# An encoder layer and a second network: four elements in flight instead of three

## The diff under test

- The second network (ffn1, ffn2, router) runs two turns behind the attention instead of one, so four elements are in flight; the loop has one turn more.
- The transposes of the next element's first norm move out of attention, behind lin1, an element earlier. The projections of q, k, v of element i + 1 start with the attention of element i; lin2 is spread over the attention.
- GpSimd, not VectorE, inverts the sums and scales the values, for 15 of 16 groups, and adds the bias of the values; ScalarE copies the projected values from PSUM.
- The additions and statistics of norms 2 and 3 move from the attention to the stretch behind it. VectorE takes over the output of norm 1 and most of norm 2 from GpSimd.
- The gain of norm 1 is multiplied into lin1's weights, its shift goes into lin1's and lin2's biases; the residual's gain is applied by GpSimd later, in attention.
- ScalarE makes six of eight high parts for ffn2, in place of VectorE.
- The exponentials have 12 slots instead of 8; lin1 uses six PSUM banks instead of four.

The diff, cut to its core (the bodies' orders; waits are left out with their helpers):

```diff
-    ES = 8
+    ES = 12
-        FFN1_BANKS = (SB[2], SB[3], QL, PV)
+        LIN1_BANKS = (QL, SB[0], PV, SB[1], SB[2], SB[3], QL, PV)
...
-        LN_AT = {
-            33: ("add", 2, 0), 34: ("stats", 2, 0), 35: ("aggr", 2, 0), 37: ("add", 2, 1),
-            39: ("stats", 2, 1), 42: ("aggr", 2, 1), 44: ("stats", 3, 0), 45: ("aggr", 3, 0),
-            50: ("stats", 3, 1), 51: ("aggr", 3, 1)}
+            (0, 0, "F", 2), (0, 1, "F", 3), (1, 0, "Q", 2), (1, 1, "Q", 3), (2, 0, "F", 4), (2, 1, "F", 5),
...
+            (13, 0, "F", 14), (14, 0, "R", 0), (14, 1, "F", 15))}
+        SPLIT_AT = (0, 2, 4, 6, 9, 11)
+        FIRST = (("F", 0), ("F", 1), ("Q", 0), ("Q", 1))
...
-            return i + 1 < B, 0 <= i < B, i >= 1
+            return i + 1 < B, 0 <= i < B, 1 <= i <= B, i >= 2      # nxt, cur, prv, old
...
 # TensorE behind the attention
+                if old:
+                    ffn1(0)
+                    ffn1(1)
+                if cur:
+                    add_pv(G - 1)
+                if old:
+                    for k in range(2, FT):
+                        ffn1(k)
+                    for k in range(4):
+                        ffn2(k)
...
+                if cur:
+                    out_project(0)
+                    out_project(1)
+                if old:
+                    ffn2(4)
+                    ffn2(5)
+                    ffn2(6)
+                if cur:
+                    y1_transposes(0)
+                if old:
+                    ffn2(7)
+                if cur:
+                    y1_transposes(1)
+                for k in range(FT):
+                    if cur:
+                        lin1(k)
+                    if has_after(i) and k in (4, 6):
+                        n = k // 2 - 2
+                        x_transposes(i + 2, n, (s_o, 4 * o + 2 * n + 2) if old else (s_atlo, 2 * (i + 2)))
...
 # VectorE behind the attention
+                if prv:
+                    add_lin2(0)
+                    add_lin2(1)
+                    stats2(0)
+                    stats2(1)
+                if old:
+                    router_weights()
+                if prv:
+                    affine(2, m, 0, z, 2, s_ga)
+                    affine(2, m, 1, z, 2, s_ga)
+                    scale2(0)
+                    scale2(1)
+                if old:
+                    ffn2_lo(0)
+                if prv:
+                    stats3(0)
+                if old:
+                    ffn2_lo(1)
+                if prv:
+                    stats3(1)
+                if old:
+                    for k in (2, 3):
+                        ffn2_hi(k)
+                        ffn2_lo(k)
+                if cur:
+                    attention_split()
...
+                if cur:
+                    add_attention(0)
+                    add_attention(1)
+                    norm1(0)
+                if old:
+                    ffn2_lo(7)
+                if cur:
+                    norm1(1)
...
 # GpSimd in the attention
+                def scale_v(gr):
+                    half, sc, par, h0 = head_of(gr, 0)
+                    pool.wait_ge(s_exp, T * i + 4 * gr + 4)
+                    pool.tensor_tensor(rZ[:, gr % 2, :], Z[:, gr, :], minus_c[:], ALU.pow).then_inc(s_rz, 1)
...
+                    pool.tensor_tensor(vpad[:, gr % 2, par, :, par * HD:(par + 1) * HD], v[:, sc, h0:h0 + 7:2, :],
+                                       rZ[:, gr % 2, :].unsqueeze(2).to_broadcast([P, 4, HD]),
+                                       ALU.mult).then_inc(s_vpad, 1)
...
+                for gr in range(G):
+                    if prv and gr in SPLIT_AT:
+                        lin2_split(2 + SPLIT_AT.index(gr))
+                    if old and gr in (5, 7):
+                        copy_x1((gr - 5) // 2)
+                    if prv and gr in (1, 3):
+                        gain_y1((gr - 1) // 2)
+                    if cur and gr < G - 1:
+                        scale_v(gr)
```

More of the change, by code:

```diff
@@ L119, in build @@
         s_w = sem("weights_loaded")
-        s_wl = [sem(f"late_weights_loaded{n}") for n in range(4)]
+        s_wl = [sem(f"late_weights_loaded{n}") for n in range(8)]
         s_lhi = sem("late_weights_hi")
-        s_w1 = sem("w1_split")
         s_llo = sem("late_weights_lo")
@@ L161, in build @@
         s_r2 = sem("lin2_residual_added")
-        s_ga = [sem(f"gain{n}_applied") for n in range(2)]
-        s_ya = [sem(n) for n in ("affine1_done", "x1_shifted")]
+        s_ga = sem("gain2_applied")
+        s_yg = sem("y1_gain_applied")
+        s_wg = sem("w1_gain_applied")
+        s_bp = sem("lin1_shift_projected")
+        s_bl = sem("lin1_bias_ready")
+        s_y1 = sem("y1_ready")
+        s_xs = sem("x_shifted")
+        s_xc = sem("x1_copied")
         s_x1 = sem("x1_ready")
@@ L189, in build, with post, tile2, qkhl @@
         s_l1g = sem("lin1_gelu")
+        def post(n):
+            return E[:, n, :]
+        def tile2(k):
+            return E[:, 4 + k, :]
+        def qkhl(job, part):
+            return aT[:, part, job % 2, :]
+        def raw_v(i, pr):
+            return E[:, 10 + pr, :] if isinstance(i, int) and i == -1 else g[:, pr, :]
+        def qk_bank(i, job):
+            return SB[job] if isinstance(i, int) and i == -1 else QL
+        def v_bank(i, pr):
+            return PV if isinstance(i, int) and i == -1 and pr == 1 else QL
+        def hs2(k, part):
+            return hs[:, k % 2, part, :] if k % 4 < 2 else nT[:, part, k % 2, :]
         def flat(t):
@@ L434, in scores @@
                     if t < 4:
-                        reached(pe, s_l1g, 8 * i - 3 + t)
+                        reached(pe, s_l1g, 8 * m + (2, 4, 5, 6)[t])
+                        if t == 0 and isinstance(i, int) and i == 0:
+                            pe.wait_ge(s_qklo, 4)
+                            pe.wait_ge(s_bl, 1)
                     else:
@@ new lines, in project_v, with lin2 @@
+                def project_v(n):
+                    if n == 0 and cur:
+                        pe.wait_ge(s_qklo, 4 * (i + 2))
+                    elif n == 2 and cur:
+                        pe.wait_ge(s_vc, 2 * (i + 1) + 1)
+                    mm = token_major(v_bank(i, n // 2)[:, (n % 2) * D:(n % 2 + 1) * D], xT, n, Wv)
+                    if n % 2 == 1:
+                        mm.then_inc(s_vp, 1)
+                def lin2(n):
+                    k, pr = n // 2, n % 2
+                    if pr == 0:
+                        pe.wait_ge(s_f2lo, 8 * m + k + 1)
+                    if k == 0 and nxt:
+                        pe.wait_ge(s_atlo, 2 * (i + 2))
+                    elif k == 0:
+                        pe.wait_ge(s_o, 4 * (i - 3) + 2 * pr + 2)
+                    mm = from_slot(k, pr, W2, 0, lin2_slot)
+                    if pr == 1:
+                        mm.then_inc(s_f2, 1)
@@ L507, in other, with router @@
+                def router():
+                    pe.wait_ge(s_ntlo, 2 * (o + 1))
+                    for n in range(CH):
+                        dst = QL[:, 2 * n * NE:2 * (n + 1) * NE].rearrange("p (r e) -> p r e", r=2)
                         for kt in range(KT):
@@ L518, in body @@
                         scores(t)
-                if isinstance(i, int) and i == 1:
-                    pe.wait_ge(s_llo, 3)
-                other("F", 0)
-                other("F", 1)
-                other("F", 2)
-                for gr in range(G + 1):
+                for kind, n in FIRST:
+                    other(kind, n)
+                for gr in range(G):
                     for j in range(4):
@@ L552, in ffn2, with out_project @@
-                    from_slot(k, 0, F2, 1)
-                    from_slot(k, 1, F2, 1).then_inc(s_n2, 1)
+                    pe.wait_ge(s_n2lo, 8 * o + k + 1)
+                    for pr in range(2):
+                        if k == 0 and prv:
+                            pe.wait_ge(s_r2, 2 * m + pr + 1)
+                        elif k == 0:
+                            pe.wait_ge(s_o, 4 * o)
+                        mm = from_slot(k, pr, F2, 1, hs2)
+                    mm.then_inc(s_n2, 1)
+                def out_project(pr):
+                    if pr == 0:
+                        pe.wait_ge(s_plo, 2 * (i + 1))
+                        if old:
+                            pe.wait_ge(s_rc, 10 * o + 1)
+                        else:
+                            pe.wait_ge(s_vc, 2 * (i + 2))
+                    for c in range(2):
+                        mm = token_major(O_BANKS[pr][:, c * D:(c + 1) * D], aT, 2 * pr + c, Wo)
+                    mm.then_inc(s_op, 1)
@@ new lines, in project_shift @@
+                def project_shift():
+                    pe.wait_ge(s_qklo, 4)
+                    for n in range(2):
+                        pe.wait_ge(s_wl[1 + n], 16)
+                    for k in range(FT):
+                        for kt in range(KT):
```

(143 more changed lines are left out.)

758 lines of the change are left out of this document (390 added, 368 removed), and 10 rows, old and new, of the table PLACES.

## The program it belongs to

```python
a = layernorm(x)                                   # norm 0, no gain or shift
q, k, v = a @ in_proj_w.T + in_proj_b
s = einsum('bthd,bshd->bhts', q, k) / sqrt(16)
post = einsum('bhts,bshd->bthd', softmax(s, axis=-2), v)   # softmax over the queries t
y = layernorm(a + gelu(post) / sqrt(512) @ out_w.T + out_b) * ln1_g + ln1_b     # norm 1
y = layernorm(y + gelu(y @ lin1_w.T + lin1_b) @ lin2_w.T + lin2_b) * ln2_g + ln2_b  # norm 2
x = x + y
n = layernorm(x)                                   # norm 3
p = softmax(n @ router_w); w = top2(p) / sum(top2(p))
x = x + (gelu(n @ w1 + b1) @ w2 + b2) * sum(w)     # "second network"
```

## The kernel as it stood

| what | us |
|---|---|
| time, median of 3 runs (3473.8 to 3479.26) | 3475.15 |
| the profiled execution's own time | 3475.99 |
| its span in the trace | 3474.2 |
| TensorE matmul busy (92%) | 3209.4 |
| VectorE busy (77%) | 2682.8 |
| ScalarE busy (64%) | 2219.6 |
| GpSimd busy (47%) | 1638.7 |

### Profiler output for the unedited kernel

One profiled execution on the slowest core, in us unless ns is written; L12 is line 12 of the kernel. 1 busy time (PEld: TensorE's weight loads), 2 busy tenths in 40 slices (PEclk: granted clock), 3 DMA queues, 4 the chain that ended last, 5 costly groups with the idle time before them and its releaser, 6 DMA issues. The chain is left out here.

```text
span 3474.2 us, 66665 instructions
## 1 busy us (share of the span) xinstructions
PE 3209.4 (92%) x19200; PEld 2260.1 (65%) x19200; DVE 2682.8 (77%) x5811; ACT 2219.6 (64%) x5184; POOL 1638.7 (47%) x2094
## 2 busy tenths in 40 slices
PE   5799999999999999999999999999999999999997
PEld 2566667666667666667666677666676666676656
DVE  5578787778777788877788877787877787777872
ACT  3556766667766667766667666667666677666672
POOL 4344454444454444545444544444544444544443
PEclk9899999999999999999999999999999999999998
DMA  5333322333322333222333223333223333223300
GB/s 161 85 92 86 91 70 58 91 91 85 91 58 67 88 90 85 82 58 79 91 85 91 74 59 85 91 85 91 68 60 91 91 85 89 56 72 86 86 19 19
DMA packets 170655, 276.30 MB, mean 80 GB/s; under 512 B 13668, under 2 KB 62952, under 8 KB 169960
## 3 DMA queue, kind: packets, MB, share of 16 engines
q1 hardware_dynamic: 170472, 274.61, 29.5%
HBM read 173.89 MB, written 100.66 MB: 79 GB/s over the span
## 5 line engine op out<-in xcount | busy, mean ns | idle before, releaser
L766 DVE TENSOR_REDUCE negmax<-score 128x1 f32<-128x512 f32 x2048 | 1328.7, 680 | 392.6 <-PE score L438 388.0
L643 ACT ACTIVATE E<-score,negmax 128x512 f32<-128x512 f32 x2048 | 1391.0, 687 | 285.1 <-DVE negmax L766 179.7
L438 PE MATMUL score<-qst,kst 128*128 128x512 f32 x2048 | 841.6, 445 | 69.4 <-ACT E L643 58.6
L438 PEld LDWEIGHTS score<-qst,kst 128*128 128x128 f32 x2048 | 374.8, 188 | 576.9 <-ACT E L643 417.3
L949 POOL TENSOR_SCALAR veps<-mv 128x2 f32<-128x2 f32 (+1 forms) x224 | 67.6, 302 | 1244.7 <-DVE mv L733 1238.8
L450 PE MATMUL pv<-E,vpad 128*32 128x512 f32 x4096 | 552.8, 612 | 54.4 <-DVE vpad L782 50.5
L417 PE MATMUL bl<-F,hs 128*128 128x256 f32 x3072 | 413.3, 282 | 48.6 <-DVE hs L863 48.6
L417 PE MATMUL bl<-W,hs 128*128 128x256 f32 x3072 | 442.0, 281 | 2.7 <-POOL hs L1003 2.6
L417 PEld LDWEIGHTS bl<-W,hs 128*128 128x128 f32 x3072 | 423.1, 188 | 29.6 <-POOL hs L1003 5.0
L417 PEld LDWEIGHTS bl<-F,hs 128*128 128x128 f32 x3072 | 388.6, 188 | 79.8 <-DVE hs L863 68.8
L643 ACT ACTIVATION_READ_ACCUMULATOR E<-score,negmax 128x1 f32 x2048 | 409.4, 200 | 0.0
(11 more groups left out here) (106 smaller groups left out, 4114.6 us busy)
## 6 DMA issues: line engine op xcount, KB each, us to landing
qst<-q_scratch SPq DMA_DIRECT2D x256, 256.0 KB, 5.2
kst<-k_scratch SPq DMA_DIRECT2D x256, 256.0 KB, 4.1
k_scratch<-qkhl SPq DMA_DIRECT2D x192, 256.0 KB
q_scratch<-qkhl SPq DMA_DIRECT2D x128, 256.0 KB
xa<-in_x SPq DMA_DIRECT2D x32, 512.0 KB, 3.4
x<-in_x SPq DMA_DIRECT2D x32, 512.0 KB, 3.3
out<-x SPq DMA_DIRECT2D x64, 256.0 KB, 2.2
E<-in_f SPq DMA_DIRECT2D x2, 1024.0 KB, 9.0
```

The source lines that it names most:

```text
L438: pe.matmul(SB[j][:], kst[:, par, j, sc * P:(sc + 1) * P], qst[:, 4 * half + j, :], start=True, stop=True).then_inc(s_score, 1)
L643: act.activation(E[:, t % ES, :], SB[t % 4][:], ACT.Exp, bias=negmax[:, t:t + 1], accum_out=Z[:, t // 4, t % 4:t % 4 + 1]).then_inc(s_exp, 1)
L766: dve.tensor_reduce(negmax[:, t:t + 1], SB[t % 4][:], AX.X, ALU.max, negate=True).then_inc(s_max, 1)
```

## Measured

New time over old: 0.9462, so faster.

The changed kernel takes 3289.43 us (median of 4 runs, 3288.58 to 3290.39) against 3476.74 us of the kernel before on the same chip: a ratio of 0.9462, 95% interval 0.9445 to 0.9478.

What follows compares the result with a forecast made beforehand. VectorE was taken to limit attention, and TensorE's work of about 99 us to floor the pass. The sum was 105 + 84 + 30 x 102 + 42 + 83 = 3374 us; predicted 3375 us, range 3310 to 3455.

Steps and rivals of the forecast that it cites:

- VectorE as the limit in attention: In attention: from 1754 to 1790 us VectorE is busy for 35.4 of 36 us while TensorE is at 32.6.
- 4 to 5 us there: In attention: time expected back per pass once VectorE loses work and TensorE sets the pace.
- 1 to 2 us behind attention: Behind attention: time expected back per pass, as VectorE gets norm steps but loses six of eight casts, 3.7 us per element.
- The fear that VectorE's chain behind attention would hold TensorE up by 5 us: Between attentions: VectorE's norms ahead of the splits delay TensorE by 5 us or more; pass 106 us, 3494 us; slower 0.14.
- a pass of 102 us: Steady pass: predicted to fall from 105.0 to 102 us, counted for 30 full passes.
- TensorE's busy time of about 99 us per pass as a floor: Steady pass: TensorE's work stays, about 99 us; only some 6 us of idle time can be won by order.
- the end of the first attention where 105 were forecast: Start of the kernel: 105 us taken up to the first attention's end.
- the pass without a second network where 84 were: The one pass lacking the second network: 25 us less work in all, estimated at 84 us.
- behind the last attention where 42 + 83 = 125 were: End of the kernel: a drain growing from 74 to about 83 us, with some 42 us before it.
- Moving the scaling of the values to GpSimd: In attention: takes 212.7 us in all, 6.6 us per element, off VectorE; GpSimd has room.

## Review

### Why the prediction was wrong in size

**The main cause of the gain: VectorE's work in attention.** The kernel went from 3476.74 to 3289.43 us. Its steady pass, the time from one element to the next, went from 104.96 to 98.77 us: 4.9 us of this came off attention (an element's first exponential to its last) and 1.3 us off the stretch behind it. In the kernel before, VectorE was busy for 54.8 of 60.1 us of attention and the maxima came late. Taking VectorE time away alone, by maxima over 272 instead of 512 columns and with nothing else of the change, brought that kernel to 3347.17 us and its attention to 56.3 us. Shorter maxima also shorten the way from one score tile to its exponential, so the opposite was run as well, with no maximum changed. Putting 15 idle maxima of 1.045 us back into the changed kernel's attention, whose own maxima kept their mean of 685 ns, brought VectorE's busy time there from 43.9 to 56.2 us and the attention from 55.2 to 59.2 us, in a turn ahead of the loop's first jump back, at full clock, with TensorE's new order, GpSimd's scaling and 12 slots all kept. So the same cause is shown from both sides.

**What the forecast had right.** It named VectorE as the limit in attention and gave 4 to 5 us there; 4.9 us came. It gave 1 to 2 us behind attention, where VectorE gives up six of eight casts; 1.3 us came. The trace shows TensorE's waits for VectorE's splits of the second network at 48.6 us before and none after, and a new wait of 26.8 us for a split of lin1's input; that part was not tried by itself. The fear that VectorE's chain behind attention would hold TensorE up by 5 us did not come true: in the steady pass TensorE waits there for 0.9 us of 43.5.

**The step that failed: a pass of 102 us.** The forecast's own parts, 4 to 5 us in attention and 1 to 2 us behind it, are 5 to 7 us off 105.0 and give 98 to 100 us. It wrote 102, as if half of that were lost again, and names no step that loses it, so why it did is not known. The pass came to 99.05 us on average over the 30 full ones and 98.77 us when steady. The one bound that the forecast gives, TensorE's busy time of about 99 us per pass as a floor, does not lead to 102 either, and it was not quite a floor: TensorE's busy time per pass itself fell from 99.05 to 97.32 us, for the same columns (615 matmuls are counted in the place of 606, since the change makes two tiles of lin1's product in halves). Busy time, as the profile counts it, runs from a matmul's start to a modelled end, and time in which matmuls overlap counts once. The score tiles' matmuls, the same 2048 in both kernels, show it (busy time, then mean ns of one):

```profile
L438 PE MATMUL score<-qst,kst 128*128 128x512 f32 x2048 | 841.6, 445 | 69.4 <-ACT E L643 58.6
L508 PE MATMUL score<-qst,kst 128*128 128x512 f32 x2048 | 784.9, 432 | 22.3 <-ACT E L788 14.7
```

2048 times 445 ns are 911 us, 70 us more than their busy time before; 2048 times 432 ns are 885 us, 100 us more after. Where they wait less for ScalarE, they overlap more. The Trainium skill warns of this measure, in "Trainium Kernel Development and Optimization", section Performance Expectations: "matmul busy time (the `TensorMatrix` row) is a bad metric for how close a kernel is to roofline, because matmuls are pipelined"; it names MFU, the share of the peak arithmetic rate, and the busy share of weight loads as the good ones. The trace agrees: busy time went down with the columns unchanged, and the weight loads took 70.01 of 104.96 us in the pass before (67%), which gave no sign of a floor at 99.

**The sum, term by term.** The 30 full passes were 30 x (102 - 99.05) = 88.5 us too long. The other terms nearly cancel, which is luck: 118.5 us to the end of the first attention where 105 were forecast (the kernel before already took 112.0), 87.7 us for the pass without a second network where 84 were, and 109.4 us behind the last attention where 42 + 83 = 125 were. That is 13.5 + 3.7 - 15.6 = +1.6 us, and 3374 - 88.5 + 1.6 = 3287.1, the span after. The range ended at 3310 us, which in the same sum is a pass of 99.9 us, so it left out most of the 98 to 100 us that the parts give; with the pass at 99 us the sum would have been 3284.

**What of the change was worth how much.** Moving the scaling of the values to GpSimd, which the forecast put first with 6.6 us of VectorE time, is worth little once the rest is moved. With the scaling back on VectorE in the changed kernel, the attention took 55.47 us, 0.2 us more, in a turn ahead of the loop's first jump back: VectorE was idle for 11.3 us there, and its busy time rose by only 3.9 us, with 292 ns for a scaling where the kernel before took 415. With the scaling and ten idle maxima of 0.67 us back, VectorE was busy for 52.7 us and the attention took 58.55 us, at a granted clock of 0.97 that has a part in this. All that was moved off VectorE together takes it below TensorE; of the parts, only the scaling was tried alone. The 12 slots for the exponentials are worth about 50 us once that is done (3339.55 us with 8 slots in the changed kernel). Alone, in the kernel before, 11 slots left the attention ahead of the first jump at 60.25 us, where it had been 60.04: the waits for slots turned into waits for maxima.

**What stays open.** That TensorE's new order of work adds something in attention was not tried by itself, and neither was any part of the 1.3 us behind attention. Shorter maxima alone left 56.3 us of attention, with ScalarE waiting 153.0 us for slots in all, and the change has 55.2 us; the slots may suffice for this last 1 us (with 8 slots in the changed kernel the attention's median is 0.7 us longer, its mean 1.2), but this is worked out from two runs and not a run of its own.

### What to carry to other kernels

Let the forecast of a pass follow the sum of its parts, and where a bound cuts that sum, say which and by how much. A TensorE busy time is a weak bound: it shrank here, for the same columns, when the matmuls waited less. Where an engine is nearly full, ask what the sum of all that moves off it is, against what is then next. Here 3.9 us more of VectorE's busy time cost the attention 0.2 us and 12.3 us more cost it 4.0, and a removed wait for buffers only became a wait for the full engine. When instructions are put into a loop's body for an experiment, compare turns before the loop's first jump back with those after it, and look at the packets of the instruction queues, or the price of the jump is taken for the effect.

### What the runs showed of the hardware that was not expected

- **A loop's body that is a little too long costs at each jump back.** The changed kernel moved 28 packets of instructions on one queue; with only 15 more instructions per element on VectorE it moved 158, and VectorE's first maximum behind each of 26 jumps came 2.5 us late (60.9 us in all, by no wait that the profile shows). This is read as VectorE's program being loaded again. The kernel before moved 159 packets too, but VectorE was idle for 8.5 us at that place, waiting for a score tile, so a late start of this size has room there. In the kernel after, VectorE has work up to the turn's end: it would pay, and 15 instructions more are enough to make it pay.
- **A stop of TensorE costs again behind it.** With the scaling back on VectorE the same 2.5 us stop occurs; TensorE was then idle for 2.6 of 8 us, and the granted clock was 0.84 and 0.74 in two windows of 4 us from the middle of these 8 on, where 1.00 is 2.4 GHz. The attention behind it took 57.05 us at a granted clock of 0.97, instead of 55.47 us at 1.00.
- **GpSimd's normalisation of 128x256 values takes 1224 ns (1218 to 1236) where it took 555 ns (551 to 558).** The change writes it as a subtraction of the mean and a multiplication, out of another tile, where it was an addition of a negated mean and a multiplication in place. The other tile is not it: the kernel before has the old form out of another tile as well, at 557 ns (third row).

```profile
L1208 POOL TENSOR_SCALAR xa<-xin,mv,rstd x128: 1218/1224/1236, 21.2 to 3009.1; 128x256 f32<-128x256 f32 x128
L959 POOL TENSOR_SCALAR xa<-xa,negmean,rstd x128: 551/555/558, 21.4 to 3195.8; 128x256 f32<-128x256 f32 x128
L959 POOL TENSOR_SCALAR y<-x,negmean,rstd x128: 552/557/564, 198.3 to 3438.4; 128x256 f32<-128x256 f32 x128
```

Whether it is the subtraction, or the mean read from the tile of the statistics, was not tried. GpSimd is busy for 64% of the span.
